# Splitting the first layer of two AND pairs by element, so that its weights are streamed once

**Trace summary.** How to read it: one execution, slowest core, us unless ns; L and a number is a source line. 1 busy time by engine, 2 the same in 40 slices (tenths; PEclk the granted TensorE clock), 3 DMA queues, 4 the chain that set the end, 5 groups by cost and what they waited for, 6 DMA issues and landing times.

```text
span 600.7 us, 7014 instructions
## 1 busy us (share of the span) xinstructions
PE 578.3 (96%) x2540; PEld 476.3 (79%) x2540; DVE 310.7 (52%) x355; ACT 157.2 (26%) x202; POOL 172.2 (29%) x158
## 2 busy tenths in 40 slices
PE   6999999999999889999999989989999899999998
PEld 6788888888888778888888778868777688888886
DVE  7533213411220753527945729997887743378242
ACT  2434223221121213322322212213222142212214
POOL 4650000172000381182670172303876430000000
PEclk8999999999999989999999989989999899999999
DMA  6831112142111132233463254323237783332220
GB/s 194 296 114 42 64 35 70 50 134 99 35 44 62 35 105 85 90 106 105 123 193 104 73 190 125 103 71 105 70 104 233 238 209 105 106 104 76 101 70 0
DMA packets 24020, 64.09 MB, mean 107 GB/s; under 512 B 8288, under 2 KB 8416, under 8 KB 24000
## 3 DMA queue, kind: packets, MB, share of 16 engines
q1 hardware_dynamic: 12528, 44.69, 22.8%
q0 software_dynamic: 11136, 18.91, 10.6%
q10 hardware_dynamic: 336, 0.23, 0.2%
HBM read 78.46 MB, written 0.00 MB: 131 GB/s over the span
## 4 chain that ended last, share of the span: by engine, by line
PE 77%; DVE 11%; DMA 6%; issue 4%; ACT 1%; DVEq 1%; POOL 0%; ACTq 0%; POOLq 0%
PE gemm L641 25%; PE gemm L645 25%; PE gemm L644 25%; DMA rows<-tables,rest_index 5%; DVE nt L469 2%; DVE w_lo L437 2%; DVE gemm L507 1%; DVE nt L578 1%; DVE x L442 1%; PE gemm L679 1%; DVE x L444 1%; DMA rows<-tables,not_index 1%; DVE hid L442 1%; DVE hid L444 0%; ACT nt L294 0%
## 5 line engine op out<-in xcount | busy, mean ns | idle before, releaser
L641 PE MATMUL gemm<-x,w_hi 128*128 128x512 f32 x552 | 219.1, 397 | 14.2 <-DVE w_lo L437 13.1
L437 DVE TENSOR_TENSOR w_lo<-w_raw,w_hi 128x1024 fp32r<-128x1024 f32 x85 | 103.7, 1221 | 245.3 <-ACT w_hi L284 245.3
L644 PE MATMUL gemm<-x,w_hi 128*128 128x512 f32 x552 | 217.4, 394 | 0.0
L645 PE MATMUL gemm<-x,w_lo 128*128 128x512 f32 x552 | 217.3, 394 | 0.0
L284 ACT ACTIVATE w_hi<-w_raw 128x1024 fp32r<-128x1024 f32 x85 | 90.2, 1061 | 417.0 <-PE gemm L641 408.5
L240 POOL DMA_INDIRECT rows<-tables,pair_index x96 | 109.7, 1143 | 239.1 <-DVE nt L469 211.2
L641 PEld LDWEIGHTS gemm<-x,w_hi 128*128 128x128 f32 x552 | 105.2, 191 | 39.9 <-DVE w_lo L437 16.6
L645 PEld LDWEIGHTS gemm<-x,w_lo 128*128 128x128 f32 x552 | 105.0, 190 | 22.3
L644 PEld LDWEIGHTS gemm<-x,w_hi 128*128 128x128 f32 x552 | 105.2, 191 | 21.6
L644 PE MATMUL gemm<-hid,w_hi 128*128 128x512 f32 x256 | 99.7, 389 | 0.0
L641 PE MATMUL gemm<-hid,w_hi 128*128 128x512 f32 x256 | 99.7, 389 | 0.0
(11 more groups left out here) (79 smaller groups left out, 183.0 us busy)
## 6 DMA issues: line engine op xcount, KB each, us to landing
w_raw<-weights SPq DMA_DIRECT2D x85, 512.0 KB, 3.3
rows<-nt POOLq DMA_DIRECT2D x16, 128.0 KB, 5.4
rows<-tables,pair_index POOLq DMA_INDIRECT x96, 2.9
rows<-tables,rest_index POOLq DMA_INDIRECT x32, 3.2
head_i<-head SPq DMA_DIRECT2D x1, 112.5 KB, 2.5
nt<-dense_t ACTq DMA_DIRECT2D x3, 32.0 KB, 4.1
nt<-w_dense ACTq DMA_DIRECT2D x3, 32.0 KB, 4.2
rows<-tables,not_index POOLq DMA_INDIRECT x4, 5.4
```

The lines of the kernel that those rows point to most:

```text
L437: nc.vector.tensor_tensor(w_lo[:, slot, :], w_raw[:, slot, :], w_hi[:, slot, :].bitcast(F32), ALU.subtract).then_inc(w_ready, 1)
L641: first = nc.tensor.matmul(dst, wh, moving[:, 0, k, :], start=start, stop=False)
L644: nc.tensor.matmul(dst, wh, moving[:, 1, k, :], start=False, stop=False)
L645: return nc.tensor.matmul(dst, wl, moving[:, 0, k, :], start=False, stop=stop)
```

**Timings so far.**

| what | value |
| --- | --- |
| timed runs, median (lowest to highest) | 604.03 us (599.22 to 605.24) |
| the profiled execution's own time, and its span | 602.52 us, 600.7 us |
| granted TensorE clock, mean over the span | 0.983 of full speed |
| PE (TensorE matmul) busy | 578.3 us (96% of the span) |
| DVE (VectorE) busy | 310.7 us (52%) |
| ACT (ScalarE) busy | 157.2 us (26%) |
| w_lo on DVE, 85 times | 1221 ns each |
| w_hi on ACT, 85 times | 1061 ns each |
| the chain of waits that ended last | PE 77%, DVE 11%, DMA 6% |

**Computes.**

```python
x_not = jnp.take(field_vectors, not_idx, axis=1)
t = jnp.tanh(jax.nn.relu(x_not @ Wn1 + bn1) @ Wn2 + bn2)
iv = field_vectors.at[:, not_idx, :].set(t)
def pair_fuse(pairs, W1, b1, W2, b2):
    v = jnp.concatenate([jnp.take(iv, pairs[:, 0], axis=1), jnp.take(iv, pairs[:, 1], axis=1)], axis=-1)
    return jax.nn.relu(v @ W1 + b1) @ W2 + b2
and_out = pair_fuse(and_pairs, Wa1, ba1, Wa2, ba2)   # two pairs
or_out = pair_fuse(or_pairs, Wo1, bo1, Wo2, bo2)     # one pair
sum_res = and_out.sum(axis=1) + or_out.sum(axis=1) + jnp.einsum('bfh,f->bh', iv, remaining)
# then: / count, and a small MLP, 1040 -> 512 -> 256 -> 1
```

**Modification.** The AND stages are cut by element, not by pair. AND_A now multiplies the first elements of both pairs (two fields) with the upper half of the weights, and ScalarE copies its 16 results, without bias or relu, into SBUF (partial). AND_B multiplies the second elements with the lower half; VectorE adds the partial results, ScalarE applies bias and relu, VectorE adds the two pairs, and the sum is split into its parts by ScalarE (high) and VectorE (low). A chunk now serves both fields, 48 matmuls of 512 columns where it served 24 before, and the AND weights are loaded and split once: 69 chunks in place of 85. The number of matmuls is the same. The high part of the pairs' input tiles is made by ScalarE, no longer by VectorE. Some of the remaining rows are added during AND_B, and the others at two to a chunk in OR, where there were three. Buffers are laid over one another to find room, and the loops over chunks are written out. The core of the diff:

```diff
-NOT1, NOT2, AND_A, AND_B, OR, SUM, TOPA, TOPB, CHUNKS = 0, 8, 16, 32, 48, 64, 80, 84, 85
-AND_AGAIN = AND_B - AND_A
...
+NOT1, NOT2, AND_A, AND_B, OR, SUM, TOPA, TOPB, CHUNKS = 0, 8, 16, 24, 32, 48, 64, 68, 69
+
+
+G_NOT1, G_NOT2, G_AND_A, G_AND_B, G_OR, G_SUM, G_TOPA, G_TOPB = 0, 16, 32, 48, 64, 72, 80, 84
...
+STAGES = (X_STAGE, X_STAGE + KT * B, 0, KT * B, 0, KT * B)
...
+ORDER = ((0, 0), (0, 1), (1, 0), (1, 1), (0, 2), (1, 2), (0, 3), (1, 3),
+         *((p, j) for p in range(2, PAIR_ELEMENTS) for j in range(HALVES)))
...
+            def convert_hi(p, j, place):
+                act.wait_ge(turned, BT * (p + 1))
+                if p < 2:
+                    act.wait_ge(activated, G_NOT2 + 4 * j + 4)
+                elif j < HALVES - 1:
+                    act.wait_ge(x_used, 2 * (HALVES - 1) * (p // 2 - 1) + (HALVES - 1) * (p % 2) + j + 1)
+                else:
+                    act.wait_ge(summed, (G_AND_A if p < 4 else G_AND_B) + 2 * KT - 1 + p % 2)
+                nc.scalar.activation(x_pair(p, j, 0), sources[:, bass.ds(place + 2 * j * B, 2 * B)], ACT.Copy
+                                     ).then_inc(x_hi, 1)
...
+            places = [place_of(2), place_of(3)]
+            for m in range(KT):
+                weight_hi(AND_A + m + 1)
+                for f in range(2):
+                    if m == KT - 1:
+                        for j in range(HALVES):
+                            convert_hi(2 + f, j, places[f])
+                    g = G_AND_A + 2 * m + f
+                    act.wait_ge(summed, g + 1)
+                    nc.scalar.activation(partial[:, f, m, :], bank(g), ACT.Copy).then_inc(activated, 1)
+
...
+            def and_second(m):
+
+                act.wait_ge(partial_added, 2 * m + 2)
+                through(G_AND_B + 2 * m + 1, ACT.Relu, C_BA1 + m, partial[:, 1, m, :])
+
+            def and_hi(m):
+                act.wait_ge(pairs_added, m + 1)
+                nc.scalar.activation(hid[:, 0, 0, m, :], bank(G_AND_B + 2 * m), ACT.Copy).then_inc(sum_hi, 1)
+
+            places = [place_of(4), place_of(5)]
+            for m in range(KT):
+                if m > 0:
+                    and_second(m - 1)
+                weight_hi(AND_B + m + 1)
+                if m > 0:
+                    and_hi(m - 1)
+                if m == KT - 1:
+                    for j in range(HALVES):
+                        convert_hi(4, j, places[0])
+                act.wait_ge(partial_added, 2 * m + 1)
+                through(G_AND_B + 2 * m, ACT.Relu, C_BA1 + m)
+            for j in range(HALVES):
+                convert_hi(5, j, places[1])
+            and_second(KT - 1)
+            weight_hi(OR + 1)
+            and_hi(KT - 1)
...
+            def turn(p):
+
+                if p < 2:
+                    dve.wait_ge(w_begun, NOT2 + 1)
+                elif p < 4:
+                    dve.wait_ge(w_begun, AND_A + 1)
+                else:
+                    dve.wait_ge(x_ready, NOT_TILES + came(p - 2, HALVES - 1))
+                for u in range(BT):
+                    dve.wait_ge(rows_in[u], rows_pair(p))
+                    nc.vector.transpose(
+                        out=staged(p)[:, :, u * P:(u + 1) * P].rearrange("p k (g c) -> p g k c", c=SQ),
+                        in_=rows[:, u, :].rearrange("p (g k c) -> p g k c", g=PER_UNIT, c=SQ)).then_inc(turned, 1)
...
+            def convert_lo(p, j, place):
+
+                dve.wait_ge(x_hi, came(p, j))
+                nc.vector.tensor_tensor(x_pair(p, j, 1), sources[:, bass.ds(place + 2 * j * B, 2 * B)],
+                                        x_pair(p, j, 0).bitcast(F32), ALU.subtract).then_inc(x_ready, 1)
...
+            def add_partial(n):
+
+                m, f = n // 2, n % 2
+                dve.wait_ge(activated, G_AND_A + n + 1)
+                dve.wait_ge(summed, G_AND_B + n + 1)
+                nc.vector.tensor_tensor(bank(G_AND_B + n), bank(G_AND_B + n), partial[:, f, m, :], ALU.add
+                                        ).then_inc(partial_added, 1)
+
+            def add_pairs(m):
+                dve.wait_ge(activated, G_AND_B + 2 * m + 2)
+                nc.vector.tensor_tensor(bank(G_AND_B + 2 * m), bank(G_AND_B + 2 * m), partial[:, 1, m, :], ALU.add
+                                        ).then_inc(pairs_added, 1)
...
+            places = [place_of(4), place_of(5)]
+            for m in range(KT):
+                if m > 0:
+                    add_partial(2 * m - 1)
+                weight_lo(AND_B + m + 1)
+                if m > 0:
+                    add_pairs(m - 1)
+                if m == 1:
+                    turn(4)
+                if m > 0:
+                    and_lo(m - 1)
+                if m == 4:
+                    turn(5)
+                if m in (5, 6):
+                    for r in range(4 * (m - 5), 4 * (m - 5) + 4):
+                        add_rest(r)
+                if m == KT - 1:
+                    for j in range(HALVES - 1):
+                        convert_lo(4, j, places[0])
+                add_partial(2 * m)
+            convert_lo(4, HALVES - 1, places[0])
+            for j in range(HALVES - 1):
+                convert_lo(5, j, places[1])
+            add_partial(2 * KT - 1)
+            convert_lo(5, HALVES - 1, places[1])
+            weight_lo(OR + 1)
+            add_pairs(KT - 1)
+            and_lo(KT - 1)
...
+            for n in range(1, 16):
+                weight_lo(OR + n + 1)
+                if n % 4 == 0:
+                    or_lo(n // 2 - 2)
+                    or_lo(n // 2 - 1)
+                if n in (1, 2):
+                    fold(4 * (n - 1))
+                if n == 3:
+                    nc.vector.memset(nt[0:DENSE_ROWS, 8:10, :], 0.0).then_inc(dense_clear, 1)
+                if 3 <= n < 15:
+                    add_rest(2 * n + 2)
+                    add_rest(2 * n + 3)
...
+            for c0, g0, p0 in ((AND_A, G_AND_A, 0), (AND_B, G_AND_B, 2)):
+                for m in range(KT):
+                    begin_chunk(c0 + m)
                     for f in range(2):
...
+                        def ready(k, p=p0 + f):
+                            if k % 2 == 0:
+                                pe.wait_ge(x_ready, NOT_TILES + came(p, k // 2))
+                        field_group(c0 + m, f, g0 + 2 * m + f, x, ready if m == 0 else nothing, used=(m == KT - 1))
...
-        by_output_tile(g["Wn1"]), by_output_tile(g["Wn2"][:, turned]), by_output_pair(g["Wa1"][pair_rows]), by_output_pair(g["Wo1"][pair_rows]),
+        by_output_tile(g["Wn1"]), by_output_tile(g["Wn2"][:, turned]), by_output_tile(g["Wa1"][:H][turned]),
+        by_output_tile(g["Wa1"][H:][turned]), by_output_pair(g["Wo1"][pair_rows]),
...
-    fields = np.concatenate([g["not_idx"].reshape(-1), g["and_pairs"].reshape(-1), g["or_pairs"].reshape(-1)])
+    fields = np.concatenate([g["not_idx"].reshape(-1), g["and_pairs"].T.reshape(-1), g["or_pairs"].reshape(-1)])
```

More of the change, by code:

```diff
@@ L81, in constants @@
     row[:, K_QUADRANT] = np.arange(P) // SQ
-    row[:, K_PAIR:] = np.tile(2 * np.arange(HALVES), PAIR_ELEMENTS)
+    row[:, K_STAGE:] = STAGES
     return row
@@ L138, in build, with bank, staged, x_pair @@
         pair_work = nt[:, 13:15, :].rearrange("p t b -> p (t b)")[:, 0:PAIR_ELEMENTS * GROUPS * FIELDS]
-        dense_raw = nt[0:DENSE_ROWS, 16, :]
-        w_dense_raw = nt[0:DENSE_ROWS, 17, :]
+        dense_raw = nt[0:DENSE_ROWS, 8, :]
+        w_dense_raw = nt[0:DENSE_ROWS, 9, :]
         def first_tile(t):
             return gemm[:, t if t < KT else 4 + t % 4, :]
-        def one(tiles, k):
-            return tiles[:, bass.ds(k, 1), :].rearrange("p o b -> p (o b)")
+        def bank(g):
+            return gemm[:, g % BANKS, :]
+        def staged(p):
+            return sources[:, STAGES[p]:STAGES[p] + KT * B].rearrange("p (k b) -> p k b", b=B)
+        def x_pair(p, j, part):
+            return x[:, p % 2, part, 2 * j:2 * j + 2, :].rearrange("p k b -> p (k b)")
+        def came(p, j):
+            return ORDER.index((p, j)) + 1
         row_quarters = tables.rearrange("r (q w) -> (r q) w", q=QUARTERS)
@@ L202, in _ @@
                 sp.dma_start(w_raw[:, c, :], weights[c]).then_inc(w_in[c], 16)
-            def load(c, source_chunk, slot):
+            sp.wait_ge(not_rows_in, 16 * BT)
+            for c in range(2, CHUNKS):
                 sp.wait_ge(w_ready, c - 1)
[L206 to L216, removed]
+                sp.dma_start(w_raw[:, c % 2, :], weights[c]).then_inc(w_in[c % 2], 16)
             sp.wait_ge(y_out, 1)
@@ L286, in through @@
[L286 to L294, removed]
@@ L301, in _ @@
             act.wait_ge(params_in, 16)
[L302 to L307, removed]
+            act.wait_ge(index_done, 1)
             for m in range(KT):
-                weight_hi(NOT2 + m + 2, m % 2)
+                if m > 0:
+                    weight_hi(NOT1 + m + 1)
@@ L312, in _ @@
                 for f in range(2):
[L313 to L323, removed]
```

(193 more changed lines are left out.)

358 lines of the change are left out of this document (139 added, 219 removed).

**Estimate beforehand.** TensorE was taken to bound the kernel, with only its idle time able to move: waits of 13.3 us plus 6.2 us of clock, 19.5 us, less about 1 us for a wait left in OR, giving 584 us, from 578 to 596.

**Effect.** The edit saved 2.8% of the run time.

The kernel after takes 586.43 us in the median of four runs (584.97 to 586.57), the kernel before 603.69 us beside it (599.22 to 605.24). The ratio is 0.9723, with a 95% interval of 0.9676 to 0.9771: faster by 17.3 us, 2.8%. The range of the forecast, 578 to 596 us, holds it.

What follows compares the result with a forecast made beforehand.

Steps and rivals of the forecast that it cites:

- The waits with the clock they cost: TensorE's idle time around the three changes of stage and the clock below full there: 13.3 + 6.2 = 19.5 us, nearly all to go.
- a remaining wait in the OR stage: In OR, a wait expected to stay after the change, about 1 us, taken off the 19.5 us gain.
- The 20 us of weight work taken off VectorE: 16 chunks removed, each 1.23 us on VectorE; mostly hidden work, so its 20 us are no gain by themselves.
- slack: In both AND stages a chunk lasts twice as long, so nearly all of TensorE's waits should go.
- ScalarE was to take half of the splits: Work moved from VectorE to ScalarE, one source of the slack; no size of its own given.
- rest rows to come two to a chunk: Rest rows come two to a chunk, one source of the slack; no size of its own given.
- the 4.6 us of transposes: In VectorE's queue, transposes standing with splits, pair sums and an 8.2 us gather ahead of a w_lo, making VectorE late.
- The other side: AND_B's eight output tiles: VectorE-ScalarE exchange and queued splits delay the next w_lo 2 us or more each; about 612 us; slower: 0.05.

**Why the prediction was right.**

The forecast was 584 us, from 578 to 596; the kernel after took 586.43 us against 603.69 us, ratio 0.9723 [0.9676, 0.9771].

**The main cause** is that VectorE's queue no longer makes TensorE wait for the low part of a weight chunk: these waits fell from 13.1 us in seven pieces to 2.8 us in one, and most of the half-speed matmuls after them went too (6.2 us of clock before, 1.7 after). Gaps and clock together make 15.0 of the 16.1 us between the two profiled spans. That it is what stands in VectorE's queue, and not the new order of the matmuls, is shown by the kernel after with three things put back (weights loaded and split twice, high parts of the splits on VectorE, all rest rows in OR): still split by element and with both staging places, it took 604.03 us, ratio 1.0022 [0.9992, 1.0053] to the old kernel, with 16.4 us of such waits and VectorE busy for 309.9 us, against 310.7 in the old kernel. That the two times are equal is partly chance, since the waits fall in other places: 0.6 us where AND_A begins, where the old kernel had 3.7, and 7.6 us around the first OR chunks, where it had 2.8. And it is not VectorE's total alone: with all rest rows back in OR it was busy for 270.1 us, and with the second field's transposes late for 269.9, against 269.8 in the new kernel, yet these two took 590.23 and 593.07 us. The order in the queue counts too.

**The waits with the clock they cost, 19.5 us in all, would nearly all go.** Right in kind and nearly in size. The stretches around the changes of stage, which lost 13.3 us of matmul time and 6.2 us of clock, lose 2.8 and 1.7 us now.

**About 1 us was left for a remaining wait in the OR stage.** This is the term that was mis-sized: the wait at the second OR chunk is 2.8 us, with 1.7 us of clock behind it, 4.5 us in all. 3.5 us more than forecast would make 587.5 us, which like the 584 fits a start at the profiled execution before, 602.52 us (from the median of 603.69 it would be 588.7), and 586.43 were measured. As the trace shows it, the last sums and splits of AND_B stand ahead of that chunk's high part on ScalarE and of its low part on VectorE, and they wait for each other; VectorE was busy for 12.98 of the 15.27 us from the first OR chunk's low part to the second's, while the first chunk lasts about 5.4 us. No run moved the second chunk's parts ahead of them, so what that would save is open. Putting the rest rows back into OR left this wait at 2.8 us, so they are not its reason.

**The 20 us of weight work taken off VectorE were to be no gain by themselves; the gain was to be slack.** Mostly borne out. With the weights streamed twice again, and all else as in the new kernel, VectorE was busy for 18.2 us more (288.0 us against 269.8), but the kernel took 589.26 us, 2.8 us more (4.3 us by the ratios to the kernel before). The change is named after its weights, and they are a small part of its gain by themselves. They count when the queue has other work: with the copies of the splits back as well, a gap of 3.9 us opened at the beginning of AND_B that neither had alone (that run moved the rest rows too, which come later in the queue). Five splits stand there between two low parts of weights, 9.4 us, and a chunk that serves one field lasts about 5.4 us.

**ScalarE was to take half of the splits, and rest rows to come two to a chunk.** Both are parts of the gain. With the high parts back on VectorE the kernel took 590.84 us and the wait at the second OR chunk grew from 2.8 to 6.9 us; with all rest rows in OR it took 590.23 us and a wait of 1.7 us came back late in OR. The single costs add up to 11.0 us by the medians and to 16.8 by the ratios, the three undone together to 17.6 and 18.0, so it is open whether together they cost more than one by one.

**What the prediction left out** is the second staging place, room in which a second field's rows can lie transposed. It named the 4.6 us of transposes as a reason of the old gap, but not what takes them away. Split by element, the second field's tiles are needed 24 matmuls after a stage begins, about 5.4 us at 226 ns each, where the old order needed the second element after 48, 10.9 us. With the second field's transposes put late again the kernel took 593.07 us, and TensorE waited 5.2 us for an input tile where AND_A begins; where AND_B begins it did not wait. Without the staging place and the three reliefs the split took 622.89 us, though the order of that run added waits of its own.

**The other side**, a VectorE and ScalarE exchange that holds each w_lo of AND_B back by 2 us (about 612 us, for which the prediction gave no sum), did not happen: from 196 to 355 us TensorE was busy for 159.00 of 159.00 us, and its one wait for a w_lo, 2.8 us, comes in OR. There the queued splits did hold a w_lo back, once.

A w_lo takes VectorE 1225 ns as the mean of 69 in the new kernel, and 1221 ns as that of 85 in the old one. The Trainium skill, page "VectorE: DVE Perf Modes", section "The TRN2 errata — SBUF-src ops pay a fixed extra latency per instruction", gives a float32 tensor_tensor add of N columns (N + 151) / 0.96 ns, an estimate of 1224 ns for 1024 columns; the traces agree within 3 ns, for a subtraction.

**What to carry to other kernels.**

When one engine runs everything in a fixed order, count what stands in its queue between two pieces that the bounding engine waits for, and compare it with the time that one piece lasts; its busy share does not tell (52% here, with 13.1 us of waits, and two kernels with the same 46% took some 4 and 7 us longer than the new one). In this kernel, work saved off the critical path paid only as far as it took away such waits, and reliefs could stand in for one another: with one chunk for each field, or with the copies back on VectorE, AND_B began without a wait, and with both (and the rest rows moved) TensorE waited 3.9 us there. A new loop order also moves when its inputs are first needed: here the first pair stage needed a second staging place, and undoing only that cost 6.7 us, by the medians more than any other single part.

**What the runs showed of the hardware.**

A short wait can cost more than itself. After the 2.8 us gap of the kernel after, the matmuls ran at half speed until 383.6 us (its chain that ended last):

```profile
379.71 0.50 PE gemm L753
...
383.15 0.43 PE gemm L755
383.58 0.28 PE gemm L753
383.86 0.23 PE gemm L754
```

0.43 us for 512 columns is the level of 1.2 GHz, 0.23 us that of 2.4 GHz; the granted clock was 0.87 from 379 to 392 us. The cost of such a gap is not fixed: with all rest rows in OR the same wait, 2.8 us at the same place, was followed by half-speed matmuls from 379.4 to 385.7 us (granted clock 0.51), 6.3 us against 3.9. The 2.4 us more at half speed are an estimate of 1.2 us of time, a part of the 3.8 us by which that kernel is slower. Gaps of 0.5 us (at 340 us, weights streamed twice) and 1.7 us (at 455 us, all rest rows in OR) were followed by matmuls at 0.23 us at once. The Trainium skill, page "TensorE: Matmul & The Clock Gate", section "Wait — 56ns, not 53.3ns?", gives 426.7 ns at the lower and 215.7 ns at the higher level for 512 columns from start to start; the lower agrees with the 0.43 us here, while at the higher one the 703 matmuls in 159.00 us come at 226 ns, 5% more.
